# A new order of work across tiles in the projection stage of a recurrent, attention and feed-forward block

**Trace summary.** The page is one execution under the profiler, slowest core; times in us unless marked ns, Lnnn a source line. Parts: engine busy times, 40 slices in busy tenths (PEclk is TensorE's granted clock), DMA queues, the critical chain, the costliest instruction groups (busy, mean ns, idle before and its releaser), DMA issues. The chain is left out here.

```text
span 8092.9 us, 160088 instructions
## 1 busy us (share of the span) xinstructions
PE 6982.8 (86%) x56680; PEld 3882.0 (48%) x56680; DVE 4681.5 (58%) x7514; ACT 3792.0 (47%) x5940; POOL 2981.4 (37%) x2952
## 2 busy tenths in 40 slices
PE   6777599999999999978369978899999999771899
PEld 3444255555555555545256645333333333340766
DVE  4666466666666666656441146677777777555211
ACT  3444355555555555545401134466666666533011
POOL 0000477777777777721003400122222222220143
PEclk9999799999999999989759999899999999885699
DMA  8666623322432232235201146433333333350111
GB/s 106 140 142 144 102 43 56 46 43 43 57 45 43 43 59 43 31 97 173 72 23 51 56 128 206 136 87 81 85 86 83 85 84 86 89 171 27 36 56 44
DMA packets 1263315, 653.12 MB, mean 81 GB/s; under 512 B 665302, under 2 KB 1244380, under 8 KB 1261404
## 3 DMA queue, kind: packets, MB, share of 16 engines
q1 hardware_dynamic: 1244508, 597.32, 33.3%
q0 software_dynamic: 18432, 50.36, 2.0%
HBM read 360.37 MB, written 285.54 MB: 80 GB/s over the span
## 5 line engine op out<-in xcount | busy, mean ns | idle before, releaser
L304 DVE TENSOR_TENSOR acc<-acc,state 128x1024 f32<-128x1024 f32 x1024 | 1262.6, 1233 | 501.5 <-PE acc L222 501.5
L319 ACT ACTIVATE state<-acc 128x1024 f32<-128x1024 f32 x1024 | 1048.8, 1024 | 1013.0 <-PE acc L250 1000.8
L1854 DVE TENSOR_REDUCE atmx<-atqp 128x2 f32<-128x1024 f32 x1024 | 1252.6, 1224 | 403.7 <-PE atqp L1773 350.0
L1908 ACT ACTIVATE atal<-atkp 128x512 f32<-128x512 f32 x2048 | 1114.1, 599 | 681.0 <-PE atkp L1782 679.7
L250 PE MATMUL acc<-dm,kr 64*128 64x256 f32 x8192 | 1129.4, 391 | 0.3 <-DVE dm L306 0.2
L193 POOL TENSOR_SCALAR kz<-kbuf,negq 128x512 f32<-128x512 f32 x256 | 655.9, 2562 | 642.5 <-PE acc L250 619.3
L250 PEld LDWEIGHTS acc<-dm,kr 64*128 64x128 f32 x8192 | 786.0, 187 | 68.9 <-issue 1.6
L199 POOL TENSOR_SCALAR kr<-krow,rowaq 128x512 f32<-128x512 f32 x512 | 792.4, 1589 | 0.0
L1752 POOL TENSOR_SCALAR_AFFINE_SELECT atlow<-atal 128x512 f32<-128x512 f32 x512 | 326.2, 637 | 1210.9 <-ACT atal L1908 1210.9
L1782 PE MATMUL atkp<-atqk 99*128 99x512 bf16 x2048 | 692.5, 387 | 53.6 <-DMA atqk<-atrow 3.9
L306 DVE TENSOR_TENSOR dm<-ret,colm 128x256 f32<-128x256 f32 x1024 | 435.3, 425 | 412.6 <-PE ret L232 412.6
(11 more groups left out here) (333 smaller groups left out, 10236.9 us busy)
## 6 DMA issues: line engine op xcount, KB each, us to landing
qk_dram<-prparts SPq DMA_DIRECT2D x384, 128.0 KB
atqk<-qk_dram SPq DMA_DIRECT2D x256, 192.0 KB, 3.0
atqk<-qk_dram SPq DMA_DIRECT2D x256, 128.0 KB, 2.8
v_rows_dram<-parts SPq DMA_DIRECT2D x32, 768.0 KB, 4.2
b_rows_dram<-parts SPq DMA_DIRECT2D x32, 768.0 KB, 6.7
rows<-v_rows_dram SPq DMA_DIRECT2D x64, 384.0 KB
rows<-b_rows_dram SPq DMA_DIRECT2D x128, 192.0 KB
xt<-in_L_attn_a_x_dram SPq DMA_DIRECT2D x32, 512.0 KB, 7.2
```

Of the source, the lines that this page charges most:

```text
L304: nc.vector.tensor_tensor(acc[:, u], acc[:, u], state[:, par, u], ALU.mult).then_inc(scaled_ready[u], 1)
L319: nc.scalar.activation(state[:, 1 - par, u], acc[:, u], ACT.Tanh).then_inc(state_ready[u], 1)
L1854: nc.vector.tensor_reduce(mx[:, e, 0, 2 * c:2 * c + 2], qp[:, c % 2], AX_X, ALU.max, negate=True).then_inc(mx_done, 1)
L1908: nc.scalar.activation(al[:, s, h], kp[:, w % 2], ACT.Exp).then_inc(ex_done, 1)
```

**Old kernel.**

| what | value |
|---|---|
| time, median of 3 (lowest to highest) | 8092.14 us (8088.13 to 8095.13) |
| the profiled execution: its time, its span | 8094.66 us, 8092.9 us |
| granted TensorE clock, mean over the span | 0.936 |
| busy over the whole span: PE, DVE, ACT, POOL | 6982.8, 4681.5, 3792.0, 2981.4 us |
| 100 to 200 us, all in the projection stage: PE, DVE, ACT busy | 77.99, 61.57, 48.48 us |
| same stretch: DMA | share 0.81, 145 GB/s |
| same stretch: granted clock | 0.98 |

**Computes.**

```python
xn = _layernorm(x)                                   # (x - mean) / sqrt(var + 1e-5)
xp = silu(einsum('btd,ed->bte', xn, W_in))           # x * sigmoid(x)
proj = lambda W: einsum('btd,md->btm', xp, W).reshape(b, t, 8, 32)
k, v, q = proj(W_k), proj(W_v), proj(W_q)
beta = sigmoid(proj(W_beta) + b_beta)
kn = k / (norm(k, axis=-1, keepdims=True) + 1e-06)
# scan over the 512 tokens, per head:
S = tanh(beta[..., None] * S + (v - S @ kn)[..., None] * kn[..., None, :])
# the kernel reads S with q and projects back; then feed-forward, attention, feed-forward
```

**Change tried.** Each engine's work is written as a list of steps, with `step(m, b)` for tile n = 4m + b. In TensorE's step come k of tile n, the first half of v and beta of n, xp's projection of n + 1, q of n, the second half of v and beta of n, the turn of k of n, and the turn of x of n + 2. x is normalised two tiles ahead instead of one, and loaded three ahead. The split of a tile into three parts, and beta's sigmoid, move into the step of the next tile. ScalarE's square roots stand in one group (deviation of n + 2, norm of n) and its sigmoids in another (silu of n + 1, then beta of n). `xp` gets a second buffer. The counts that semaphores were credited with at the start are replaced by waits that are left out where nothing has to be waited for. The loop body holds four tiles instead of two. The operations on data and their shapes are the same.

```diff
-        xp = sb("xp", [P, 2, 512])
+        xp = sb("xp", [P, 2, 2, 512])
...
-        rest = sb("rest", [P, 2, 2048])
+        rest = sb("rest", [P, 2048])
...
-        TILES = NB // 4 * TT
-        def tiles(eng, starts, body):
-            for start in starts:
-                start(0, 0)
-            with eng.Fori(0, TILES // 2 - 1) as m:
-                for e in (0, 1):
-                    body(m * 2 + e, e, lambda k: starts[k](m * 2 + e + 1, 1 - e))
-            body(TILES - 2, 0, lambda k: starts[k](TILES - 1, 1))
-            body(TILES - 1, 1, lambda k: None)
+        def wait(eng, s, n):
+            if not isinstance(n, int) or n > 0:
+                eng.wait_ge(s, n)
+        def valid(m, b):
+            return not isinstance(m, int) or 0 <= m * 4 + b < TILES
+        def steps(eng, step):
+            for j in range(-3, 4):
+                step(j // 4, j % 4)
+            with eng.Fori(1, TILES // 4 - 1) as m:
+                for b in range(4):
+                    step(m, b)
+            for j in range(TILES - 4, TILES + 1):
+                step(j // 4, j % 4)
...
+            def load(B, tt):
+                n, e = B * 4 + tt, tt % 2
+                wait(sp, xn_done, n * 4 - 4)
+                sp.sem_inc(passed, 1)
+                sp.dma_start(xt[:, e], x[bass.ds(B * 4, 4), tt * P:tt * P + P, :].rearrange("b t d -> t b d")).then_inc(x_loaded[e], 16)
...
+            def store_parts(B, tt):
+                sp.wait_ge(part3, B * 4 + tt + 1)
+                sp.sem_inc(passed, 1)
...
+            def step(m, b):
+                before = (m + (b - 1) // 4, (b - 1) % 4)
+                if valid(m, b + 3):
+                    load(m + (b + 3) // 4, (b + 3) % 4)
+                if valid(m, b - 1):
+                    store_k(*before)
+                if valid(m, b):
+                    store_kn(m, b)
+                if valid(m, b - 1):
+                    store_parts(*before)
+                if valid(m, b):
+                    store_q(m, b)
+            steps(sp, step)
...
+            def turn_x(n):
+                pe.wait_ge(xn_done, n * 4 + 4)
+                wait(pe, q_put, n - 1)
+                wait(pe, xnT_done, n)
...
+            def project_in(n):
+                pe.wait_ge(xnT_done, n + 1)
+                wait(pe, k_put, n - 1)
+                wait(pe, xp_done, n)
...
+            def project_vb(n, e, h):
+                wait(pe, v_put, n * 4 + 2 * h)
+                wait(pe, b_put, n * 4 + 2 * h)
...
+            def project_q(n, e, turns_put):
+                pe.wait_ge(xnT_done, turns_put)
...
+            def turn_k(n, gated):
+                pe.wait_ge(kn_done, n + 1)
+                pe.wait_ge(xp_done, gated)
...
+            def step(m, b):
+                n, e = m * 4 + b, b % 2
+                reached = n + 2 if valid(m, b + 1) else TILES
+                if valid(m, b):
+                    project_k(n, e)
+                    project_vb(n, e, 0)
+                if valid(m, b + 1):
+                    project_in(n + 1)
+                if valid(m, b):
+                    project_q(n, e, reached)
+                    project_vb(n, e, 1)
+                    turn_k(n, reached)
+                if valid(m, b + 2):
+                    turn_x(n + 2)
+            steps(pe, step)
...
+            def first_rest(n):
+                dve.wait_ge(part1, n + 1)
+                wait(dve, part2, n)
+                wait(dve, part3, n)
...
+            def last_part(n):
+                dve.wait_ge(part2, n + 1)
+                nc.vector.tensor_tensor(parts[:, 2], rest[:], parts[:, 1], ALU.subtract).then_inc(part3, 1)
...
+            def step(m, b):
+                n, e = m * 4 + b, b % 2
+                if valid(m, b + 1):
+                    put_x(n + 1)
+                if valid(m, b - 1):
+                    put_k(n - 1)
+                if valid(m, b + 2):
+                    statistics(n + 2, e, m * 2 + (b + 2) // 2)
+                if valid(m, b - 1):
+                    first_rest(n - 1)
+                if valid(m, b):
+                    squares(n)
+                if valid(m, b + 2):
+                    inverse_deviation(n + 2)
+                if valid(m, b):
+                    normalise_k(n)
+                    put_b(n, 0)
+                if valid(m, b + 2):
+                    normalise(n + 2, e)
+                if valid(m, b - 1):
+                    last_part(n - 1)
+                if valid(m, b + 1):
+                    silu(n + 1, 1 - e)
+                if valid(m, b):
+                    put_b(n, 1)
+            steps(dve, step)
...
+            def beta(n):
+                act.wait_ge(b_put, n * 4 + 4)
+                act.sem_inc(passed, 1)
+                both = vb[:, :, 1].rearrange("p q b c -> p q (b c)")
+                nc.scalar.activation(both, both, ACT.Sigmoid).then_inc(b_sig, 1)
+            def first_part(n):
+                wait(act, vb_stored, n * 32)
+                act.wait_ge(v_put, n * 4 + 4)
+                act.wait_ge(b_sig, n + 1)
+                act.sem_inc(passed, 1)
+                nc.scalar.copy(parts[:, 0], vb[:].rearrange("p q x b c -> p (q x b c)")).then_inc(part1, 1)
+            def second_part(n):
+                act.wait_ge(rest1, n + 1)
+                nc.scalar.copy(parts[:, 1], rest[:]).then_inc(part2, 1)
...
+            def put_v(n, h):
+                act.wait_ge(b_put, n * 4 + 2 * h + 2)
+                if h == 0:
+                    wait(act, rest1, n)
+                act.sem_inc(passed, 1)
+                for b in (2 * h, 2 * h + 1):
+                    nc.scalar.copy(vb[:, :, 0, b], vbp[:, b % 2, 0:256].rearrange("p (q c) -> p q c", q=4)).then_inc(v_put, 1)
...
+            def step(m, b):
+                n = m * 4 + b
+                if valid(m, b - 1):
+                    beta(n - 1)
+                    first_part(n - 1)
+                if valid(m, b):
+                    square_k(n)
+                if valid(m, b + 2):
+                    deviation(n + 2)
+                if valid(m, b):
+                    norm_k(n)
+                    put_v(n, 0)
+                if valid(m, b - 1):
+                    second_part(n - 1)
+                if valid(m, b + 1):
+                    sigmoid(n + 1)
+                if valid(m, b):
+                    put_q(n)
+                    put_v(n, 1)
+            steps(act, step)
```

More of the change, by code:

```diff
@@ L436, in project_phase @@
         vbp = ps("p_vb", [P, 2, 512])
+        TILES = NB // 4 * TT
         ident_zero, ident_ready, eps_ready, zero_ready, zero_stored, bias_loaded = map(
@@ L445, in project_phase @@
         k_put, q_put, vb_done, v_put, b_put, b_sig = map(sem, ("s_kput", "s_qput", "s_vb", "s_vput", "s_bput", "s_bsig"))
-        part1, rest1, part2, part3 = map(sem, ("s_part1", "s_rest1", "s_part2", "s_part3"))
-        dve_passed = sem("s_dpass")
+        part1, rest1, part2, part3, passed = map(sem, ("s_part1", "s_rest1", "s_part2", "s_part3", "s_pass"))
         k_stored, q_stored, kn_stored, vb_stored = map(sem, ("s_kst", "s_qst", "s_knst", "s_vbst"))
@@ L480, in _ @@
                 sp.dma_start(qT[:, :, 0:1], zero[:]).then_inc(zero_stored, 16)
[L482 to L491, removed]
-                             ).then_inc(kn_stored, 16)
[L493 to L498, removed]
+            def load(B, tt):
[3 more added lines that the diff above has]
+                sp.dma_start(xt[:, e], x[bass.ds(B * 4, 4), tt * P:tt * P + P, :].rearrange("b t d -> t b d")).then_inc(x_loaded[e], 16)
@@ new lines, in store_k, with store_kn @@
+            def store_k(B, tt):
+                sp.wait_ge(k_put, B * 4 + tt + 1)
+                sp.sem_inc(passed, 1)
+                sp.dma_start(kT[:, bass.ds(B * 8, 8), tt * P:tt * P + P], k_out[:]).then_inc(k_stored, 16)
+            def store_kn(B, tt):
+                sp.wait_ge(kn_done, B * 4 + tt + 1)
+                sp.sem_inc(passed, 1)
+                sp.dma_start(kN[tt * P:tt * P + P, bass.ds(B, 1)].rearrange("t o m -> t (o m)"), kn[:].rearrange("p b c -> p (b c)")
+                             ).then_inc(kn_stored, 16)
@@ L499, in store, with store_q @@
+            def store_q(B, tt):
+                sp.wait_ge(q_put, B * 4 + tt + 1)
+                sp.sem_inc(passed, 1)
+                sp.dma_start(qT[:, bass.ds(B * 8, 8), tt * P + 1:tt * P + P + 1], q_out[:]).then_inc(q_stored, 16)
+            def store_parts(B, tt):
+                sp.wait_ge(part3, B * 4 + tt + 1)
+                sp.sem_inc(passed, 1)
+                now, u, z = slice(tt * P, tt * P + P), bass.ds(B // 4, 1), B % 4
                 part = parts[:].rearrange("p s (q x c) -> p (s q) x c", q=4, x=2)
@@ L502, in store @@
                              ).then_inc(vb_stored, 16)
[L504 to L512, removed]
+            def step(m, b):
[11 more added lines that the diff above has]
+            steps(sp, step)
             for s in (k_stored, q_stored, kn_stored, vb_stored):
```

(186 more changed lines are left out.)

**Forecast.** The prediction took the split's ring through its single buffer, 21.8 us per tile, to bound the changed projection stage: 31 x (25.5 - 21.8) = 115 us less, about 5 us back, so 110 us and 7983 us, range 7952 to 8035 us.

**Outcome.** New time over old: 0.9867, so faster.

| | before | after |
|---|---|---|
| time, median | 8093.64 us (4 runs, 8088.13 to 8100.09) | 7988.17 us (4 runs, 7976.01 to 7992.23) |
| the profiled execution's span | 8092.9 us | 7985.8 us |
| first to last start of the k matmuls, projection stage | 64.52 to 854.65 us | 61.95 to 731.28 us |
| end of the projection stage (first work of the scan on POOL) | 889.82 us | 772.91 us |
| scan: start of its first to that of its last product of beta and state | 949.8 to 3510.9, 2561.1 us | 832.5 to 3404.2, 2571.7 us |

The kernel became faster: the ratio is 0.9867, 95% interval 0.985 to 0.9884, or 105 us. The projection stage is 117 us shorter (889.8 - 772.9) and the scan 10.6 us longer; the rest, before and behind the scan's steps, moved by less than 1 us.

The account below looks back on a forecast made before the run.

Parts of the forecast that it names:

- The old limit: TensorE, with 5.4 us of waits per tile that the new order covers: Projection stage: TensorE bounds a 25.5 us tile, busy about 20.1 us; other tiles' matmuls go over its 5.4 us of waits.
- The new limit: the split's ring through its single buffer, about 21.8 us: Projection stage: a tile's first cast waits until the stores of the tile before have landed, 21.8 us with handoffs.
- The forecast's 1.5 us of TensorE's waits for silu: Projection stage: TensorE would wait about 1.5 us per tile for silu, which stands behind the last part on VectorE.
- The size of the ring: Split: cast 1.9, rest 2.3, to v's copies 4.8, cast 1.9, last part 2.3, landing about 8: 21.2 us, with handoffs 21.8.
- the way to a slower kernel: Projection stage: parts' stores land 5 us later or more behind loads and q stores; ring 26 us per tile, kernel 8110 us.
- TensorE's floor, 20.1 to 20.3 us a tile: Projection stage: TensorE busy about 20.1 us per tile at full clock; a tile about 20.3 us if nothing else bound.
- 5 us back for the deeper pipeline: Projection stage: filling a deeper pipeline gives back about 5 us of the 115 us won.
- The other stages stay as they are.: Outside the projection stage: no change in time, as the change acts in the projection stage alone.
- the sum of 110 us: Whole kernel: 31 x (25.5 - 21.8) = 115 us less, about 5 us back for filling the pipeline: 110 us gained.

**Why the prediction was right, and where its terms were off.**

The forecast was 7983 us, within 7952 to 8035, faster with chance 0.93. The kernel took 7988.17 us against 8093.64. The main cause of the gain: TensorE's matmuls for the next tile, and the split of the tile before, now run where TensorE used to wait. A tile needs 18.9 us of TensorE when nothing holds it up; it took 25.5 us before and 21.6 us after. What kept it from 18.9 is the ring through the parts' single buffer: first cast, rest, second cast, last part, the stores, and only then the next tile's first cast. Point by point:

- **The old limit: TensorE, with 5.4 us of waits per tile that the new order covers.** Right. Tiles, by the start of their k matmuls, went from 25.5 to 21.6 us ((731.28 - 61.95) / 31). With only the next tile's projection put back behind q, v and beta, the kernel took 8055 us, and TensorE waited 2.6 us a tile for silu instead of 1.5.
- **The new limit: the split's ring through its single buffer, about 21.8 us.** Right, and this is what sets the time after the change. The first cast waited for the stores of the tile before in each tile but the first, 128.8 us in 28 tiles. With a second buffer for the parts and nothing else, those waits vanished, a tile took 19.1 us instead of 21.7 and the kernel 7919 us. The forecast's 1.5 us of TensorE's waits for silu were measured as 43.1 us in 28 tiles, 1.5 us a tile.
- **The size of the ring.** Right only in sum, which is luck. The undisturbed ring was 20.5 us, as the last part reached the next cast in 7.3 us instead of 8, and handoffs cost almost nothing. The missing 1.2 us were tiles of 22 to 31 us in which the stores of the parts landed late, once after 17.4 us instead of 6.5. Most of it comes from the store of q, whose rows in HBM were 513 floats apart: an estimated 28% of its packets took over 100 ns, where 29 ns is the median. With rows 640 floats apart none did, no landing took over 8.1 us, and the spacing fell from 21.73 to 20.87 us. The forecast named late landings only as the way to a slower kernel.
- **TensorE's floor, 20.1 to 20.3 us a tile.** Too high, by 1.2 to 1.4 us. It was taken from busy time in a stage where TensorE waited. With two buffers for the parts TensorE was busy 97 to 100%, and the same matmuls took 18.9 us: a group of eight xp matmuls is shown as 3.60 us, yet the next group starts 3.43 us after it. It did not matter here, because the ring was longer.
- **5 us back for the deeper pipeline.** About right. By the k matmuls 31 x 3.9 = 120.8 us were won; the first tile began 2.6 us sooner and the stretch from the last k matmuls to the stage's end grew from 35.2 to 41.6 us: 3.9 us back.
- **"The other stages stay as they are."** This step failed. The scan took 10.6 us more for the same instructions. With the old order of work and only the loop body of the projection stage made four tiles long, the scan was 7.2 us longer too. The added time stands in steps of over 4 us, nearly all at turns of the scan's loop: they cost 74.2 us more than usual steps, against 56.8 before the change. That points to the length or place of the code ahead of the scan. It is not shown beyond scatter, as each scan time is from one execution; which of the two it is, and by what rule, no run tells.

So the sum of 110 us was met by 105 us (107.1 in the two profiled executions: 116.9 from the stage, 10.6 given back in the scan, 0.8 elsewhere) with two misses against each other, which is luck: the stage won 7 us more than forecast, the scan gave back 10.6.

What makes the gain is a pair. Put back alone, the delayed split costs all of it (8150.6 us, 26.4 us a tile, slower than before), and TensorE's order costs 67 us of it. A split in its own tile holds up VectorE's copies of x and k, which TensorE needs first; it must be out of their way before TensorE's order is worth anything. The wait also cost clock: in the tile looked at TensorE stood idle for 4.9 us and ran the next group at 1.2 GHz. The longer loop body alone was worth 0.44 us a tile in the old order, and 9 us of the kernel in a single run. What normalising x two tiles ahead and the grouping of roots and sigmoids brought was not tried alone.

**What to carry to other kernels.**

Once the busiest engine's waits are covered, look for the ring that remains: follow a single buffer from its write through its readers and its store back to the next write, and add it up before giving the engine its floor. A second buffer for 24 KB a partition instead of 12 was here worth 69 us more, two thirds of what the whole new order had brought. A slow transfer that nothing waits for can still be costly, if it delays one that is waited for. The slow packets of q were there before the change too, where no landing of beta's store took over 7.4 us. Whether the shorter tile or the new order of transfers made them costly was not separated.

**What the runs showed of the hardware.**

- Some of the packets of 512 bytes to HBM are slow where rows are 513 floats apart, so that they begin on any multiple of 4 bytes. In the changed kernel 5.6% of all packets of that size took over 100 ns, the longest 2765 ns; with the rows of q 640 floats apart none did, the longest took 85 ns, and the median was 29 ns in both. The mean fell from 41.4 to 30.5 ns. If q's fifth of the packets carries all of that, an estimate, its packets took 2.7 times as long as the others. The Trainium skill, DMA: Bandwidth & Descriptors, "How a descriptor splits into AXI transactions", says that a transaction that reads has to start on a multiple of 256 bytes, so that a piece that begins elsewhere needs one more. If the same held for writes, an estimate of the cost would be 3 transactions for 2; the traces show more than that, and the measurement decides.
- Slow stores slow the loads issued next to them. With the store of q right ahead of the load of x, 40% of the load's packets of 1024 bytes took over 100 ns and the mean was 174 ns; with the rows of q 640 floats apart it was 0.2%, and 46 ns.
- The 4-byte writes of the zero column go ahead of the first loads of x. With rows of q 2560 instead of 2052 bytes apart, VectorE's wait for the first x fell from 32.3 to 13.5 us. Nothing else of that edit runs so early, but it is one execution of each. The packets of 4 bytes took 671 us together before that, summed over the 16 DMA engines, and 212 us with the wider rows.
- A stall at a loop's turn seems to depend on code elsewhere. The scan's instructions did not change, yet it took 2561.1 us before, 2568.3 with the longer loop ahead of it, 2571.7 after and 2583.8 with two buffers for the parts, each in one execution. The Trainium skill, Runtime: NRT & Kernel Launch, "Instruction fetch mechanics", says that a taken branch to a page that isn't loaded stalls the engine until it is fetched. The trace agrees in that the stalls come once per turn of the loop; it shows them as time in which an engine waited for nothing it records, not as a fetch.
